# Memory layer: keys turned by 128-wide transposes and placed by halves, and the reads of the expert results split over a layer boundary

### Which function is being tuned?

```python
def step(carry, inp):
    mem, z = carry
    q_s, k_s, v_s, qn_s, kn_s = inp
    scores = jnp.einsum('bhnd,bhmd->bhnm', q_s, k_s) * SCALE
    scores = jnp.where(mask, scores, -jnp.inf)
    sdpa = jnp.einsum('bhnm,bhmd->bhnd', jax.nn.softmax(scores, axis=-1), v_s)
    sq = elu1(qn_s)
    num = jnp.einsum('bhnk,bhkv->bhnv', sq, mem)
    den = jnp.einsum('bhnk,bhk->bhn', sq, z)[..., None]
    out = beta * (num / (den + 1e-06)) + (1.0 - beta) * sdpa
    sk = elu1(kn_s)
    prev_v = jnp.einsum('bhnk,bhkv->bhnv', sk, mem) / jnp.einsum('bhnk,bhk->bhn', sk, z)[..., None]
    mem = mem + jnp.einsum('bhnk,bhnv->bhkv', sk, v_s - prev_v)
    z = z + sk.sum(axis=2)
    return ((mem, z), out)
```

### Which lines change?

The keys of a unit are turned in four calls, each of four 128x128 transposes: one call takes all 128 tokens of one stream, so both chunks at once, where a call before took one chunk of both streams in eight products with the identity. In the turned bank the partitions are tokens, chunk 0 in the lower half and chunk 1 in the upper; the state's update wants streams in the halves. ACT therefore copies each half by itself, to the half of `skt` that belongs to the stream, in one of two buffers (one for each chunk). All four calls stand in the first half of the unit, and the second half has none. In the layers that follow an expert layer, the reads of batches 2 to 7 of the expert results are issued at the start of the next layer's block; those of batches 0 and 1 stay at the end of the expert layer.

```diff
+def read_results(sp, s, batches):
+    for b in batches:
+        sp.dma_start(s.rs[:, batch(b)].rearrange("p (n f) -> p n f", n=4),
+                     s.moe_out[SPARE + b * T:SPARE + b * T + T, :].rearrange("(n p) f -> p n f", p=P)).then_inc(s.read_back[b], 16)
...
     @block.sync
     def _(sp):
+        read_results(sp, s, range(2, B))
         start_counters(sp, s.next_counters, s.freed, done // B)
...
-    skt = f32(CH * P)
+    skt = f32(2 * CH * P).rearrange("p (c n) -> p c n", c=2)
...
-        def keys_turned(u, c, n):
-            bank = take("keys", u, c, n)
+        def keys_turned(u, n, st):
+            bank = take("keys", u, n, st)
             for k in range(4):
-                for st in range(2):
-                    a = 128 * st + 64 * c
-                    mm = pe.matmul(bank[half(st), P * k:P * k + P], skq[:, u % 2, KEY, 4 * n + k, a:a + 64], s.ident,
-                                   start=True, stop=True)
+                mm = pe.transpose(bank[:, P * k:P * k + P], skq[:, u % 2, KEY, 4 * n + k, 128 * st:128 * st + 128], s.ident)
             mm.then_inc(skt_ready, 1)
 
         def update_state(u, c):
             m = chunk(u, c)
-            pe.wait_ge(skt_kept, cntp(u, 14, 2 * m + 2))
+            pe.wait_ge(*kept(u, c, 4))
             pe.wait_ge(moved, moves(u, c))
...
             keys_turned(u, 0, 0)
+            keys_turned(u, 0, 1)
             project(u + 1, 3)
-            keys_turned(u, 0, 1)
+            keys_turned(u, 1, 0)
             recall_queries(u, 0, (gram_kept, cnt(u, 2, 2)))
+            keys_turned(u, 1, 1)
             inner_keys(u, 0)
...
             values(u + 1, 2)
-            if m + 1 < LAST:
-                keys_turned(u, 1, 0)
             inner_keys(u, 1)
             if u + 2 < UNITS:
                 project(u + 2, 0)
-            if m + 1 < LAST:
-                keys_turned(u, 1, 1)
             values(u + 1, 3)
...
-        def keys_kept(u, c, n):
-            m = chunk(u, c)
-            act.wait_ge(skt_ready, cntp(u, 14, 2 * m + n + 1))
-            act.wait_ge(state_ready, cntp(u, 7, m))
-            act.activation(skt[:, 512 * n:512 * n + 512], turn_bank("keys", u, c, n), ACT.Copy).then_inc(skt_kept, 1)
+        def keys_kept(u, n, st):
+            act.wait_ge(skt_ready, cnt(u, 4, 2 * n + st + 1))
+            act.wait_ge(state_ready, cntp(u, 7, chunk(u, 0)))
+            for c, counter in ((0, first_kept), (1, second_kept)):
+                if chunk(u, c) < LAST:
+                    act.activation(skt[half(st), c, 512 * n:512 * n + 512], turn_bank("keys", u, n, st)[half(c), :],
+                                   ACT.Copy).then_inc(counter, 1)
...
             keys_kept(u, 0, 0)
+            keys_kept(u, 0, 1)
             exponent(u + 1, 3)
-            keys_kept(u, 0, 1)
+            keys_kept(u, 1, 0)
+            keys_kept(u, 1, 1)
             exponent(u + 1, 4)
...
             values_kept(u + 1, 2)
-            if more:
-                keys_kept(u, 1, 0)
             if u + 2 < UNITS:
                 exponent(u + 2, 0)
-            if more:
-                keys_kept(u, 1, 1)
             values_kept(u + 1, 3)
...
-        for b in range(B):
-            sp.dma_start(s.rs[:, batch(b)].rearrange("p (n f) -> p n f", n=4),
-                         s.moe_out[SPARE + b * T:SPARE + b * T + T, :].rearrange("(n p) f -> p n f", p=P)).then_inc(s.read_back[b], 16)
+        read_results(sp, s, range(2))
```

More of the change, by code:

```diff
@@ L1180, in infini_layer @@
     d_placed = sem("d_placed")
-    skt_ready, skt_kept, state_ready, state_kept = (
-        sem("skt_ready"), sem("skt_kept"), sem("state_ready"), sem("state_kept"))
+    skt_ready, first_kept, second_kept, state_ready, state_kept = (
+        sem("skt_ready"), sem("first_kept"), sem("second_kept"), sem("state_ready"), sem("state_kept"))
     q_ready, o_kept, ot_ready, ot_kept, out_ready, x_added = (
@@ L1250, in moves, with kept @@
         return ONE + u // 4 * (4 * 128 + 3 * 256) + u % 4 * 384 + (384 if c else 128)
+    def kept(u, c, n):
+        return (second_kept, cntp(u, 12, u % 4 * 4 + n)) if c else (first_kept, cnt(u, 4, n))
     def turn_order():
@@ L1255, in turn_order @@
         for u in range(UNITS):
-            ahead, more = u + 1 < UNITS, chunk(u, 1) < LAST
+            ahead = u + 1 < UNITS
             order += [("values", u + 1, 0)] if ahead else []
-            order += [("keys", u, 0, 0), ("keys", u, 0, 1)]
+            order += [("keys", u, n, st) for n in range(2) for st in range(2)]
             order += [("values", u + 1, 1)] if ahead else []
@@ L1261, in turn_order @@
             order += [("values", u + 1, 2)] if ahead else []
-            order += [("keys", u, 1, 0), ("keys", u, 1, 1)] if more else []
             order += [("values", u + 1, 3), ("densities", u + 1)] if ahead else []
@@ L1276, in given_back @@
         if what == "keys":
-            return skt_kept, cntp(u, 14, 2 * chunk(u, use[2]) + use[3] + 1)
+            return kept(u, 1 if chunk(u, 1) < LAST else 0, 2 * use[2] + use[3] + 1)
         if what == "out":
@@ L1445, in update_state @@
                         mm = pe.matmul(s.psum[half(e), KB + st, ID * k:ID * k + ID],
-                                       skt[half(st), P * k + 64 * e:P * k + 64 * e + 64], dch[half(st), a:a + ID],
+                                       skt[half(st), c, P * k + 64 * e:P * k + 64 * e + 64], dch[half(st), a:a + ID],
                                        start=k == 0, stop=False, skip_group_check=True)
@@ L1529, in closing_step @@
             recall_keys(u, 0)
-            keys_turned(u, 0, 0)
-            keys_turned(u, 0, 1)
+            for n in range(2):
+                for st in range(2):
+                    keys_turned(u, n, st)
             recall_queries(u, 0, (gram_kept, cnt(u, 2, 2)))
@@ L1649, in closing_step @@
             softmax_exp(u, 1)
-            keys_kept(u, 0, 0)
-            keys_kept(u, 0, 1)
+            for n in range(2):
+                for st in range(2):
+                    keys_kept(u, n, st)
             second_half_placed(u)
@@ L2456, in build @@
         s.scrap = sb("scrap", [P, 1])
-        s.work = sb("work", [P, 27000])
+        s.work = sb("work", [P, 28100])
         wi = s.work[:, s.work.shape[1] - INT_COLS:].bitcast(I32)
```

### Where does the old version spend its time?

One profiled execution on the slowest core, in us unless ns is written; L12 is line 12 of the kernel. 1 busy time (PEld: TensorE's weight loads), 2 busy tenths in 40 slices (PEclk: granted clock), 3 DMA queues, 4 the chain that ended last, 5 costly groups with the idle time before them and its releaser, 6 DMA issues. The chain is left out here.

```text
span 2069.8 us, 64350 instructions
## 1 busy us (share of the span) xinstructions
PE 1730.4 (84%) x26892; PEld 1032.7 (50%) x26892; DVE 1488.9 (72%) x2794; ACT 979.9 (47%) x1689; POOL 873.6 (42%) x875
## 2 busy tenths in 40 slices
PE   6999999997398569898999899888974795889976
PEld 2222222222288347676777677766752783333432
DVE  4888888882655488888888888888737462687874
ACT  3687887775011444444444444444331122656653
POOL 1444444430645175555555655555505351112110
PEclk7899999998599789999999999999996896999998
DMA  6930000002122100000000000000021221000000
GB/s 242 417 132 1 2 1 1 2 1 92 44 62 62 43 7 19 19 19 10 20 20 16 17 21 19 9 19 19 19 98 36 58 69 48 1 0 6 10 11 16
DMA packets 55433, 88.27 MB, mean 43 GB/s; under 512 B 10112, under 2 KB 42240, under 8 KB 54784
## 3 DMA queue, kind: packets, MB, share of 16 engines
q1 hardware_dynamic: 50048, 73.90, 10.2%
q0 software_dynamic: 5120, 10.53, 1.6%
HBM read 27.47 MB, written 46.43 MB: 36 GB/s over the span
## 5 line engine op out<-in xcount | busy, mean ns | idle before, releaser
L1088 DVE TENSOR_REDUCE work<-psum 128x1 f32<-128x512 f32 x512 | 325.5, 685 | 67.1 <-PE psum L926 54.5
L1019 ACT ACTIVATE work<-psum 128x512 f32<-128x512 f32 x512 | 277.7, 597 | 90.9 <-PE psum L937 78.7
L926 PE MATMUL psum<-work 32*128 32x512 bf16 x1024 | 197.3, 395 | 13.1 <-POOL work L868 6.0
L937 PE MATMUL psum<-work 32*128 32x512 bf16 x1024 | 199.3, 383 | 9.4 <-ACT work L1019 9.4
L1559 ACT ACTIVATE work<-psum 128x512 f32<-128x512 f32 x128 | 76.4, 597 | 250.1 <-PE psum L1318 249.9
L1670 POOL TENSOR_TENSOR work<-work,w 128x512 f32<-128x512 f32 x128 | 139.5, 1090 | 109.8 <-DVE work L1755 104.2
L1318 PE MATMUL psum<-xn,w 128*128 128x256 f32 x512 | 146.9, 411 | 32.1 <-DVE work L1759 24.3
L1680 POOL TENSOR_TENSOR work<-work 64x512 f32<-64x512 f32 x128 | 162.5, 1270 | 21.6 <-PE psum L1340 13.7
L2169 POOL DMA_INDIRECT moe_out<-work x96 | 98.2, 1023 | 118.0 <-DVE work L2384 98.2
L949 PE MATMUL psum<-work 128*32 128x512 f32 x1024 | 137.3, 608 | 4.9 <-ACT work L1019 4.9
L926 PEld LDWEIGHTS psum<-work 32*128 32x128 bf16 x1024 | 44.9, 92 | 191.6 <-DVE work L1088 114.7
(11 more groups left out here) (332 smaller groups left out, 3881.7 us busy)
## 6 DMA issues: line engine op xcount, KB each, us to landing
moe_in<-sq SPq DMA_DIRECT2D x64, 512.0 KB, 6.3
sq<-work SPq DMA_DIRECT2D x320, 32.0 KB
work<-expert_w SPq DMA_DIRECT2D x2, 4624.0 KB, 14.1
work<-moe_in SPq DMA_DIRECT2D x52, 129.0 KB, 2.3
rs<-moe_out SPq DMA_DIRECT2D x16, 256.0 KB, 4.5
w<-weights SPq DMA_DIRECT2D x1, 3440.0 KB, 13.1
x<-x_in SPq DMA_DIRECT2D x4, 512.0 KB, 5.4
out<-x SPq DMA_DIRECT2D x8, 256.0 KB, 2.0
```

What stands on the lines that cost most here:

```text
L926: mm = pe.matmul(bank_of("max", n), qop[rows(r), Q % QBUF, part, qt * P:(qt + 1) * P], kop[rows(r), Q // KV % 2, part, :], start=part == 0 ...
L937: mm = pe.matmul(bank_of("exp", n), kop[rows(r), Q // KV % 2, part, kt * P:(kt + 1) * P], qop[rows(r), Q % QBUF, part, :], start=part == 0 ...
L1019: act.activation(E[:, kt % 2, r, :], bank_of("exp", n), ACT.Exp).then_inc(exped, 1)
L1088: dve.tensor_reduce(mx[:, Q % 2, qt, r:r + 1], bank_of("max", n), AX.X, ALU.max).then_inc(maxed, 1)
```

### What were the times without the change?

| what | value |
|---|---|
| time, median of 3 runs | 2073.84 us (2069.57 to 2077.69) |
| the profiled execution's own time | 2071.66 us |
| its span in the trace | 2069.8 us |
| PE busy | 1730.4 us (84%), 26892 instructions |
| DVE busy | 1488.9 us (72%) |
| ACT busy | 979.9 us (47%) |
| POOL busy | 873.6 us (42%) |
| memory layer, 1050 to 1150 us of the span | PE 89.7, DVE 82.7, ACT 43.2, POOL 58.3 us busy |

### What happened to the run time?

The kernel now needs 0.51% less time.

| | before | after |
|---|---|---|
| time, median of 11 runs each | 2072.7 us (2068.73 to 2077.69) | 2064.46 us (2055.4 to 2067.84) |
| ratio to before, 95% interval | | 0.9949 [0.9934, 0.9964] |
| span in the trace | 2069.8 us | 2062.6 us |
| PE busy, instructions | 1730.4 us, 26892 | 1723.6 us, 26252 |
| ACT busy | 979.9 us | 1014.0 us |

The changed kernel is faster by 0.5%: 8 us by the medians, 11 by the ratio. The rows that answer to the earlier trace rows, from the timeline of the kernel after: the second half of the unit that stands in the same part of the layer.

A forecast was written before the change was run, and what follows sets the result against it. The prediction took TensorE as busy for nine tenths of the memory layer, held up here and there by VectorE. It summed 12 us (keys) and 6 us (reads) to 18 us plus a little, giving 2054 us, range 2042 to 2067.

The forecast's parts named there:

- The wait grows by as much: Second half of a memory-layer unit: without the first group of identity products, TensorE's 0.74 us wait for VectorE grows 1.0 us.
- 1.0 us per unit reaches the end: 12 us: Memory layer: of 2.05 us of key turning leaving a unit's second half, the second group's 1.0 us shortens the kernel.
- The two boundaries: Ends of expert layers: six of eight reads move behind the boundary, saving 2.5 us at the memory layer, 3.7 in the tail.
- ACT's doubled copies cost nothing: Unit's first half: 112 copies of 587 ns for 56, 2.3 us more; ACT idles about half the time, so nothing counted.
- A little for fewer instructions: Whole kernel: a small unquantified gain from fewer instructions, on top of the 18 us.
- The way to a slower kernel: Every unit: third transposed bank and projections' exponents, behind ACT's copies, hold up VectorE 1.5 to 2 us; about 2087 us; slower 0.06.

### Why was the prediction half right?

The forecast was 2054 us with a range of 2042 to 2067, a gain of 18 us and a little; measured were 2064.46 us, ratio 0.9949 [0.9934, 0.9964]. The time lies near the upper end of the range. The direction and the mechanisms held, the gain came out at about half; what the sum lacked was TensorE's clock.

**The main cause.** The changed kernel spent more time at the lower of TensorE's two clock levels (1.2 GHz in place of 2.4). Its mean granted clock was 0.925 over 11 executions, that of the kernel before 0.931 over 23: about 310 and 287 us at half clock, 23 us more. At an equal clock the gain is the one that was forecast. At a mean clock of 0.928 two executions of the changed kernel took 2055.75 and 2059.14 us and three of the kernel before 2074.67 to 2076.38 us, some 18 us apart. An estimate from all 64 executions of the six kernels that were run, by a straight line of time against time at half clock with one slope for all: each us at half clock goes with 0.32 us, and at equal time at half clock the changed kernel is ahead by 17 us, the keys' change alone by 10 and the reads' change alone by 7, with a standard error of about 1 us each. Such a line shows that time and clock go together, and not which comes first; that a fall costs time is read from the stretches below.

One place of the falls is shown, with what prevents them there. The key transposes take 2 us of TensorE work out of the second half of a unit. One of these lengthens TensorE's wait for VectorE from 0.74 to 1.76 us, which was foreseen. Behind the longer wait TensorE's granted clock fell to half for a part of the next stretch in 6 of 13 units of the profiled run (mean 0.79 to 0.83 over the stretch), in 3 of 13 in a run with the keys' change alone, and never in this stretch of the kernel before. With its "issue" waits taken off, the stretch is 6.9 us where the clock stays and 8.4 us where it falls: 1.5 us each, 9 us in the profiled run. With a product whose result is thrown away put into the wait, and nothing else moved, the clock stayed at 1.00 in this stretch in all 13 units, the mean stretch fell from 8.49 to 7.63 us and the kernel took 2052.48 us. That this is so close to the forecast is in part luck: of the 12.1 us between the two traces 4.5 lie ahead of the first expert layer, in code that is the same, and 7.9 in the memory layer.

These 9 us are what the falls cost, not what the change added. In units 1 to 13 the kernel before was at half clock for 13.7 us too, elsewhere in its units, the changed kernel for 20.5 us, all of it behind this wait; the kernel before with the reads alone moved, where the wait is short, also came to 20.5 us. So it is not shown how far the longer wait adds falls and how far it draws them to its place. With the wait filled 3.4 us were left, with the next unit's values moved into it none.

The Trainium skill, page "TensorE: Matmul & The Clock Gate", section "HAM oscillation — how this bites in real kernels", tells of a kernel whose bursts of matmuls are parted by waits for a DMA: in every one of these waits the clock gate drops, so that the next burst begins slow, and the remedy there is an order of the loops in which TensorE stays warm. The traces agree in kind, but not in every wait: no fall in 26 stretches with the wait filled, 9 in 26 with the wait open.

**Point by point.**

- "The wait grows by as much": right, 0.74 to 1.76 us.
- "1.0 us per unit reaches the end: 12 us": the step that failed, by its size. The stretch itself lost the 1.0 us (7.9 to 6.9 us, without "issue" waits and falls). The change of the keys alone, however, was worth 5.8 us (0.9972 [0.9957, 0.9987]), at a mean clock of 0.927 in place of 0.931; at an equal clock it would be some 10 us, by the estimate above. The term took the clock as unchanged.
- The two boundaries, 2.5 and 3.7 us for the moved reads: right within the noise. With the reads moved and the keys turned as before the kernel gained 5.4 us (0.9974 [0.9957, 0.9992]). By the traces it is 4.6 us at the first boundary, of which the memory layer's opening gives 2.2 back, and 3.3 us at the second. Before, TensorE's first work of the layer began with the layer; now it begins 1.3 us later and waits for the read.
- ACT's doubled copies cost nothing: nearly right. They are 112 of 591 ns, and TensorE's matmuls waited 2.8 us for them in the whole layer. The sum for them was off: eight copies in a unit's first half in place of two are 3.5 us more there; 2.3 us more is the balance of the whole unit, whose second half has two fewer.
- "A little for fewer instructions": small. The "issue" waits, in which TensorE waited for nothing that the profile shows, are 0.86 us in the stretch before and 0.82 us after; over units 1 to 13 together 24.6 and 22.1 us.
- The way to a slower kernel, VectorE held up by the copies in every unit, did not occur: in the unit that was compared VectorE's operations start within 0.2 us of each other in both kernels, counted from the same operation some 12 us earlier, up to the stretch behind the longer wait.

**What stays open.** The wait does not decide alone: in 17 of 26 units with the long wait the clock stayed up, and so it did in the six waits of 1.75 or 1.76 us in the two kernels that still turn keys in the second half. What tells these apart was not tried. Nor was it tried what makes the clock fall elsewhere: most of the changed kernel's extra time at half clock in its trace, 18 of 31 us, lies in the opening of the memory layer, and all five changed kernels show it (44.6 to 45.9 us there, 28.2 before). The last two units were about 2 us longer in the changed kernel and near 5 us with the keys alone; they were at half clock for 13.7 and 17.1 us there, and for 6.8 before, which would account for it, but no run isolates it. The spread of the changed kernel, 2055.4 to 2067.84 us, goes with the clock: the four fastest of its 11 executions had a mean of 0.926 to 0.928, the other seven 0.922 to 0.925.

### What carries over to other kernels?

Work taken off an engine that then waits for another can be worth less than nothing: on TensorE the longer wait was at times followed by a stretch at half clock, and that price is not in any sum of durations. Compare two kernels at an equal mean granted clock as well as by their medians, and count the time at half clock in the whole of a stage, not only where the falls are expected: the kernel before had such falls too, in other places. When a change opens a wait of a microsecond or more in a busy stretch, read the granted clock of the stretch behind it, unit by unit, and move independent work into the wait; here the next unit's values, put there, brought the kernel to 2049.63 us. Then look for the next wait in line: there TensorE waited 8.3 us for a transfer that had been hidden.

### What did the runs show of the hardware?

A wait of 1.76 us of TensorE, in stretches where it is otherwise busy for nine tenths, was followed by a granted clock of 0.79 to 0.83 over the next 8 to 10 us in 9 of 26 cases of the two kernels that turn all keys in the first half, and in none of six in the two others; waits of 0.67 to 0.78 us never were, in 46. Stretches at half clock came in other places as well, 13.7 us in 13 units of the kernel before. A product that computes nothing of use, 1.1 us long, made a kernel with it faster than the one without, 2052.48 against 2064.46 us. A copy of 64x512 float32 by ACT took 591 ns, one of 128x512 587 ns. Four 128x128 float32 transposes took about 0.5 us (median 0.53) where the eight products with the identity for the same bank had taken 1.02 us.
